# One feature unit per K tile instead of two, and feature units in pairs

### Which function is being tuned?

```python
def _softmax_kernel(x, R):
    n = jnp.sqrt(jnp.sum(x * x, axis=-1, keepdims=True))
    x = x / jnp.maximum(n, 1e-06)
    p = jnp.einsum('...d,ed->...e', x, R)                     # R: 32 x 64
    feats = jnp.concatenate([jnp.sin(p), jnp.cos(p)], axis=-1)
    return feats / math.sqrt(F)
...
k = jnp.repeat(k, H // HKV, axis=1)        # each key head serves two query heads
v = jnp.repeat(v, H // HKV, axis=1)
qp, kp = _softmax_kernel(q, rand_matrix), _softmax_kernel(k, rand_matrix)
kv = jnp.einsum('bhsf,bhsd->bsfd', kp, v)  # summed over the heads
out = jnp.einsum('bhsf,bsfd->bhsd', qp, kv)
```

### What does the change do?

A K tile has one unit, made as a Q tile's is: two matmuls, each with 64 columns of the feature matrix, write the features of the tile's two heads into 64 rows each. The features are stored once, and the attention stage loads them twice, into the two halves of the partitions, by two transfers of half the size. There are 96 units where there were 128. Units of all tiles but the last four are issued in pairs, (n - 1, n) for odd n, two slots behind the product of tile n; drains, scales, fractions, sines, spreads and stores follow the same pairs. The lags and the numbers of buffers stay.

```diff
         def units_at(g):
 
-            if 0 <= g - K_TILES - UNIT_LAG < K_TILES:
-                n = g - K_TILES - UNIT_LAG
-                return (2 * n, 2 * n + 1)
-            return (g - UNIT_LAG,) if SLOTS + UNIT_LAG <= g < ALL + UNIT_LAG else ()
+            n = tile_of(g - UNIT_LAG)
+            if n is None:
+                return ()
+            return (n,) if n >= QK - BATCH else (n - 1, n) if n % 2 else ()
...
             def spread_norms(e):
-                n = tile_of_unit(e)
-                sp.wait_ge(norm_stored, 16 * BATCH * (n // BATCH + 1))
+                sp.wait_ge(norm_stored, 16 * BATCH * (e // BATCH + 1))
                 if e >= SPREADS:
                     sp.wait_ge(frac_done, e - SPREADS + 1)
                 for half in range(2):
-                    row = 2 * (n % BATCH) + (e % 2 if e < A_UNITS else half)
-                    src = norm_scratch[n // BATCH, row:row + 1, :].to_broadcast([HEAD, TOK_BLOCK])
+                    row = 2 * (e % BATCH) + half
+                    src = norm_scratch[e // BATCH, row:row + 1, :].to_broadcast([HEAD, TOK_BLOCK])
...
             def load_k(t):
...
                 first = t % TILES * P
-                sp.dma_start(kraw[t % 2][:], feats[tile_at(t) // TILES, :, 0:KV_HEADS, first:first + P]).then_inc(k_in[t % 2], 16)
+
+                for half in range(2):
+                    src = k_feats[tile_at(t) // TILES, :, 0:KV_HEADS, first:first + P]
+                    sp.dma_start(kraw[t % 2][half * HEAD:(half + 1) * HEAD, :, :], src).then_inc(k_in[t % 2], 16)
...
             def rope(g, n):
...
                 if n >= STACKS:
-                    dve.wait_ge(p_done, units_through(n - STACKS))
+                    dve.wait_ge(p_done, n - STACKS + 1)
...
             def unit(e):
-                n = tile_of_unit(e)
-                pe.wait_ge(roped, n + 1)
+                pe.wait_ge(roped, e + 1)
                 if e >= 2:
                     pe.wait_ge(drained, e - 1)
-                if e < A_UNITS:
-                    nc.tensor.matmul(pair_ps[e % 2][:], feat_w[:], stacked[n % STACKS][e % 2][:], start=True, stop=True).then_inc(p_done, 1)
-                else:
-                    for j in range(2):
-                        rows = slice(j * HEAD, (j + 1) * HEAD)
-                        last = nc.tensor.matmul(pair_ps[e % 2][rows, :], feat_w[:, rows], stacked[n % STACKS][j][:], start=True, stop=True)
-                    last.then_inc(p_done, 1)
+                for j in range(2):
+                    rows = slice(j * HEAD, (j + 1) * HEAD)
+                    last = nc.tensor.matmul(pair_ps[e % 2][rows, :], feat_w[:, rows], stacked[e % STACKS][j][:], start=True, stop=True)
+                last.then_inc(p_done, 1)
...
-    feat_scratch = dram("feat_scratch", (blocks, KV_HEADS + HEADS // 2, P, TOK_BLOCK))
+    feat_scratch = dram("feat_scratch", (blocks, (KV_HEADS + HEADS) // 2, P, TOK_BLOCK))
```

More of the change, by code:

```diff
@@ L243, in attention_phase @@
     A_TILES = blocks * K_TILES
-    A_UNITS = 2 * A_TILES
     QK = A_TILES + blocks * Q_TILES
-    UNITS = A_UNITS + blocks * Q_TILES
     BATCH = 4
@@ L254, in attention_phase @@
     STRIP = P // BATCH
-    assert K_TILES == TILES == BATCH and Q_TILES == SLOTS and UNITS == 2 * A_UNITS and ALL % MM_BANKS == 2
+    assert K_TILES == TILES == BATCH and Q_TILES == SLOTS and ALL % MM_BANKS == 2
     tiles = tokens // P
@@ L426, in attention_phase @@
         feats = feat_scratch.rearrange("b u p n -> b p u n")
+        k_feats = feat_scratch.rearrange("b u (c d) n -> b d (u c) n", d=HEAD)
         x_rows = x.rearrange("(h n g) d -> n h g d", h=HEADS, g=GROUP // 2)
@@ L463, in column_of, with feature_of, stage_of @@
             return Q_TILES + n % K_TILES if n < A_TILES else (n - A_TILES) % Q_TILES
[L465 to L470, removed]
+        def feature_of(n):
+            return feat_scratch[place_of(block_of(n)), n % K_TILES if n < A_TILES else K_TILES + (n - A_TILES) % Q_TILES]
+        def stage_of(e):
+            return (e + STAGES - SLOTS) % STAGES
         def units_at(g):
-            if 0 <= g - K_TILES - UNIT_LAG < K_TILES:
-                n = g - K_TILES - UNIT_LAG
-                return (2 * n, 2 * n + 1)
-            return (g - UNIT_LAG,) if SLOTS + UNIT_LAG <= g < ALL + UNIT_LAG else ()
+            n = tile_of(g - UNIT_LAG)
+            if n is None:
+                return ()
+            return (n,) if n >= QK - BATCH else (n - 1, n) if n % 2 else ()
         def front_at(g):
@@ L583, in store_feature @@
                 sp.wait_ge(sin_done, e + 1)
-                dst = feat_scratch[place_of(e // SLOTS), e // A_UNITS * KV_HEADS + e % SLOTS]
-                sp.dma_start(dst, stage[e % STAGES][:]).then_inc(feat_stored[e % STAGES], 16)
+                sp.dma_start(feature_of(e), stage[stage_of(e)][:]).then_inc(feat_stored[stage_of(e)], 16)
             def stored(e):
-                sp.wait_ge(feat_stored[e % STAGES], 16 * (e // STAGES + 1))
+                sp.wait_ge(feat_stored[stage_of(e)], 16 * (e // STAGES + 1))
             def load_block(bk, parts):
                 b, pairs, groups = bk % 2, Q_TILES // TILES, GROUPS // TILES
-                for e in range(A_UNITS + bk * SLOTS, A_UNITS + (bk + 1) * SLOTS):
+                for e in range(A_TILES + bk * SLOTS, A_TILES + (bk + 1) * SLOTS):
                     stored(e)
@@ L603, in load_block @@
                     u, n = slice(part * pairs, (part + 1) * pairs), slice(part * groups, (part + 1) * groups)
-                    src = feats[blocks - 1 - bk, :, KV_HEADS + part * pairs:KV_HEADS + (part + 1) * pairs, :]
+                    src = feats[blocks - 1 - bk, :, K_TILES + part * pairs:K_TILES + (part + 1) * pairs, :]
                     sp.dma_start(qf[b][:, u, :], src).then_inc(block_in[b], 16)
@@ L610, in load_k @@
                     sp.wait_ge(turned, blocks * TILES)
-                    for e in range(A_UNITS - STAGES, A_UNITS):
+                    for e in range(A_TILES - STAGES, A_TILES):
                         stored(e)
@@ L620, in load_x @@
                     for b in (2 * t, 2 * t + 1):
-                        stored(UNITS - 1 - (UNITS - 1 - b) % STAGES)
+                        stored(QK - 1 - (stage_of(QK - 1) - b) % STAGES)
                 elif t < XR:
@@ L701, in _ @@
                     sp.wait_ge(norm_done, BATCHES)
-                    sp.wait_ge(frac_done, UNITS)
+                    sp.wait_ge(frac_done, QK)
                     sure_route.load(sp, order_masks, token_ids, count_up, SURE_AT)
@@ L730, in scale @@
                 pool.wait_ge(spread_in[e % SPREADS], 32 * (e // SPREADS + 1))
-                nc.gpsimd.tensor_tensor(stage[e % STAGES][:], stage[e % STAGES][:], spread[e % SPREADS][:], ALU.mult).then_inc(scaled, 1)
+                nc.gpsimd.tensor_tensor(stage[stage_of(e)][:], stage[stage_of(e)][:], spread[e % SPREADS][:], ALU.mult).then_inc(scaled, 1)
             def scale_of(t):
@@ L838, in fraction @@
             def fraction(e):
-                t, w = stage[e % STAGES], spread[e % SPREADS]
+                t, w = stage[stage_of(e)], spread[e % SPREADS]
                 dve.wait_ge(scaled, e + 1)
@@ L848, in late_slots @@
                 rope(ALL - 1, QK - 1)
-                dve.wait_ge(p_done, units_through(QK - 2))
+                dve.wait_ge(p_done, QK - 1)
                 for c in range(SUBS):
@@ L1029, in drain @@
                 if e >= STAGES:
-                    act.wait_ge(feat_stored[e % STAGES], 16 * (e // STAGES))
-                nc.scalar.activation(stage[e % STAGES][:], pair_ps[e % 2][:], ACT.Copy).then_inc(drained, 1)
+                    act.wait_ge(feat_stored[stage_of(e)], 16 * (e // STAGES))
+                nc.scalar.activation(stage[stage_of(e)][:], pair_ps[e % 2][:], ACT.Copy).then_inc(drained, 1)
             def sine(e):
                 act.wait_ge(frac_done, e + 1)
-                nc.scalar.activation(stage[e % STAGES][:], stage[e % STAGES][:], ACT.Sin, bias=phases[:, 1:2],
+                nc.scalar.activation(stage[stage_of(e)][:], stage[stage_of(e)][:], ACT.Sin, bias=phases[:, 1:2],
                                      scale=-TURN).then_inc(sin_done, 1)
@@ L1065, in lay_out @@
             def lay_out(t):
-                act.wait_ge(k_in[t % 2], 16 * (t // 2 + 1))
+                act.wait_ge(k_in[t % 2], 32 * (t // 2 + 1))
                 if t == 0:
@@ L1254, in output @@
                     pe.wait_ge(w_lo_done, (5 + h) * KT)
-                    pe.wait_ge(drained, UNITS - 1 + h)
+                    pe.wait_ge(drained, QK - 1 + h)
                 if t:
```

### What does the profiler show before the change?

The page is one execution under the profiler, slowest core; times in us unless marked ns, Lnnn a source line. Parts: engine busy times, 40 slices in busy tenths (PEclk is TensorE's granted clock), DMA queues, the critical chain, the costliest instruction groups (busy, mean ns, idle before and its releaser), DMA issues.

```text
span 2882.9 us, 41443 instructions
## 1 busy us (share of the span) xinstructions
PE 2778.2 (96%) x15924; PEld 2180.7 (76%) x15924; DVE 1697.5 (59%) x2507; ACT 844.0 (29%) x1114; POOL 452.1 (16%) x495
## 2 busy tenths in 40 slices
PE   7999999999999799999699999999999999999997
PEld 6777777666666688887578878888887888888885
DVE  7887876777677666669545444444464444444444
ACT  3333333334344323322331112212243112112212
POOL 1222221111111334333400010000022000000003
PEclk9999999999999899999799999999999999999998
DMA  6566534444546777675421112111135111111112
GB/s 225 186 228 226 205 118 147 135 157 149 189 143 182 201 189 181 165 181 127 142 91 44 51 44 89 44 45 51 50 102 161 44 51 51 44 48 54 44 44 59
DMA packets 225428, 337.69 MB, mean 117 GB/s; under 512 B 51648, under 2 KB 117824, under 8 KB 225280
## 3 DMA queue, kind: packets, MB, share of 16 engines
q1 hardware_dynamic: 212144, 298.42, 34.4%
q0 software_dynamic: 7952, 27.81, 3.3%
q10 hardware_dynamic: 5184, 9.44, 1.0%
HBM read 242.90 MB, written 92.70 MB: 116 GB/s over the span
## 4 chain that ended last, share of the span: by engine, by line
PE 24%; issue 23%; DMA 1%; POOL 1%; ACT 1%; DVE 0%; SPq 0%; ACTq 0%; POOLq 0%; DVEq 0%
PE f_h_ps L1852 12%; PE f_o_ps L1874 12%; DMA f_raw<-in_w 1%; DMA out_x<-f_acc,chosen 0%; POOL out_x L1500 0%; PE f_h_ps L1813 0%; ACT f_w_hi L1708 0%; DVE f_w_lo L1579 0%; POOL out_x L1546 0%; POOL f_var_eps L1478 0%; POOL f_rows L1487 0%; POOL f_rstd L1482 0%; ACT f_act_out L1717 0%; ACT f_acc L1690 0%; PE f_o_ps L203 0%
## 5 line engine op out<-in xcount | busy, mean ns | idle before, releaser
L1591 DVE TENSOR_TENSOR f_acc<-f_o_ps,f_acc 128x512 f32<-128x512 f32 x512 | 345.6, 688 | 230.0 <-PE f_o_ps L1874 229.3
L1874 PE MATMUL f_o_ps<-f_w_hi,f_h_hi 128*128 128x512 f32 x1024 | 400.3, 391 | 11.2 <-DVE f_acc L1591 9.5
L1852 PE MATMUL f_h_ps<-f_xt_hi,f_w_hi 128*128 128x512 f32 x1024 | 401.4, 392 | 3.5 <-DVE f_xt_lo L1602 3.5
L1874 PE MATMUL f_o_ps<-f_w_lo,f_h_hi 128*128 128x512 f32 x1024 | 399.3, 390 | 0.0
L1874 PE MATMUL f_o_ps<-f_w_hi,f_h_lo 128*128 128x512 f32 x1024 | 399.2, 390 | 0.0
L1852 PE MATMUL f_h_ps<-f_xt_lo,f_w_hi 128*128 128x512 f32 x1024 | 399.0, 390 | 0.0
L1852 PE MATMUL f_h_ps<-f_xt_hi,f_w_lo 128*128 128x512 f32 x1024 | 398.9, 390 | 0.0
L1708 ACT ACTIVATE f_w_hi<-f_raw 128x1024 fp32r<-128x1024 f32 x128 | 135.2, 1057 | 877.6 <-DMA f_raw<-in_w 877.5
L826 DVE SCALAR_TENSOR_TENSOR p_stacked<-p_mm,p_bias,p_cs 64x512 f32<-64x512 f32 x384 | 287.9, 750 | 138.8 <-ACT p_squares L1021 85.5
L1579 DVE TENSOR_TENSOR f_w_lo<-f_raw,f_w_hi 128x1024 fp32r<-128x1024 f32 x128 | 156.2, 1221 | 333.4 <-ACT f_w_hi L1708 333.4
L731 POOL TENSOR_TENSOR p_stage<-p_stage,p_spread 128x512 f32<-128x512 f32 x128 | 169.6, 1330 | 508.5 <-DMA p_spread<-norm_scratch 496.7
(11 more groups left out here) (244 smaller groups left out, 4495.5 us busy)
## 6 DMA issues: line engine op xcount, KB each, us to landing
f_raw<-in_w SPq DMA_DIRECT2D x128, 512.0 KB
p_spread<-norm_scratch SPq DMA_DIRECT2D x256, 128.0 KB, 3.8
feat_scratch<-p_stage SPq DMA_DIRECT2D x128, 256.0 KB, 2.9
p_xt<-in_x SPq DMA_DIRECT2D x32, 512.0 KB, 3.9
m_kraw<-feat_scratch SPq DMA_DIRECT2D x32, 512.0 KB, 8.1
m_qf<-feat_scratch SPq DMA_DIRECT2D x32, 512.0 KB, 5.6
m_xr<-in_x SPq DMA_DIRECT2D x32, 512.0 KB, 7.7
out_x<-m_xr SPq DMA_DIRECT2D x32, 512.0 KB, 4.5
```

Of the source, the lines that this page charges most:

```text
L1591: nc.vector.tensor_tensor(acc[at], o_ps[j % O_BANKS][:], acc[at], ALU.add).then_inc(added, 1)
L1852: last = nc.tensor.matmul(h_ps[b][f][:], a, w, start=(k == 0 and t == 0), stop=(k == KT - 1 and t == 2))
L1874: last = nc.tensor.matmul(o_ps[j % O_BANKS][:], a, b, start=(f == 0 and t == 0), stop=(f == FT - 1 and t == 2))
```

### What were the times without the change?

| | before |
|---|---|
| median time, us | 2888.1 (2886.75 to 2892.88) |
| profiled execution: its time, us | 2884.73 |
| profiled execution: its span, us | 2882.9 |
| TensorE matmul busy | 2778.2 us (96%) |
| VectorE busy | 1697.5 us (59%) |
| ScalarE busy | 844.0 us (29%) |
| GpSimd busy | 452.1 us (16%) |
| unit matmuls of K tiles (128*128) | 128 records, 64.8 us |
| unit matmuls of Q tiles (128*64) | 256 records, 69.0 us |

### What was expected?

TensorE was taken to bound both sweeps: 22.6 us less in the first, 9.9 in the second, 4 back for norm products, sum 28, 2 left for new waits. Forecast 2862 us, 8 times in 10 between 2853 and 2874.

### What happened to the run time?

New time over old: 0.9887, so faster.

| | before | after |
|---|---|---|
| median, us | 2887.43 (2885.58 to 2892.88) | 2855.45 (2853.32 to 2858.37) |
| ratio, 95% interval | | 0.9887 [0.9875, 0.9899] |
| span of the profiled execution, us | 2882.9 | 2856.6 |

The account below looks back on a forecast made before the run.

Parts of the forecast that it names:

- The price of a unit: TensorE's gap between product matmuls: 0.87 us full-width, 1.20 us half-width, of which 0.33 us is shape change, once per run.
- The second sweep: Q units and norms: 76.8 us of units become 66.9 us, 9.9 us less; 4 us counted back for 16 norm products.
- VectorE's relief counts only as slack: Both sweeps: work taken from VectorE, ScalarE, GpSimd and DMA engines, 32 of 128 units, counts only as slack.
- 2 us of new waits: Allowance of 2 us, since two units at once make VectorE's and GpSimd's load uneven, though units have two slots of lag.
- The rival on the slower side: TensorE waits 1.2 us in each of 46 pair slots; 55 us come back, about 2915 us; slower given 0.03.

### Why was the prediction right about the direction, and where it missed?

**The main cause, shown.** The kernel became 32 us faster (2887.43 to 2855.45 us) because TensorE, which hardly ever waits in the two projection sweeps, has less to do in them: four full-width K units of 0.87 us became one pair of half-width units of 2.07 us, and Q units that cost 1.20 us singly stand in pairs. In the first sweep VectorE had to be relieved as well, as is shown below. When TensorE was made to do each K unit's matmuls twice, and every other engine kept its relief, 26.9 us came back (2882.39 us). When the pairs of the Q units alone were put into the old kernel, it went to 2878.37 us, a ratio of 0.9972 [0.9963, 0.9982], with 7.0 us less in the second sweep.

**The price of a unit: right.** The forecast split a half-width unit into 0.87 us of matmul and 0.33 us for the change of shape, paid once for a run of units. A pair then costs 2.07 us, and the trace shows 2.07 us. A block of the first sweep was forecast to lose 4 x 0.87 - 2 x 0.33 = 2.82 us and lost 2.84 us (57.03 to 54.19 us, mean of five). That the mean agrees so closely is partly luck, since both sides hold waits: four of the five blocks took 56.7 us before, and the two quietest took 53.8 and 53.9 us after. The Trainium skill, TensorEngine Tiling (Array Packing), Tiling Modes, has a rule for this: "Changing tiling mode (not just tile) drains the TensorE". The trace agrees in so far as two half-width units that stand together cost 2.07 us and not twice 1.20 us; that a drain makes the 0.33 us is not shown by a run.

**The second sweep: right, a little low.** 9.9 us less 4 us for norm products that stand alone were forecast, 5.9 us; 7.0 us were measured from slot 68 to slot 127, chiefly since a norm product loses less than was counted: it opens a gap of 1.19 us alone and 1.00 us beside a unit, so each of them costs 0.2 us and not 0.25 us or more.

**The term that was missing: a wait between the sweeps.** This is the larger part of the miss from 26 to 32 us. Before, VectorE had the fraction of one K unit ahead of the last split of the Q weights. That fraction waited 5.55 us for GpSimd; TensorE then waited 2.69 us for the weights and ran on at half the clock, which cost some 1.5 us more (that part is chance: with only the Q units paired it waited 2.23 us there, and the clock stayed at full). The pairs move this fraction one slot later, behind the split. With single units in the changed kernel the wait was there (3.80 us), though VectorE had the small number of units; with only the last K block's four units paired it was gone, and the stretch between the sweeps fell from 55.80 to 50.09 us. So the place of the unit took the wait away, not the work that was saved. Of the 8.2 us that this stretch lost, the forecast's unit prices explain 3.5 us: six full-width units and two single half-width ones (7.6 us) became two pairs (4.1 us).

**"VectorE's relief counts only as slack": wrong.** The forecast took VectorE for free because TensorE was busy 98.9 of 100 us. The missing 1.1 us were the sign: they are two waits of 0.57 us for rows that VectorE had yet to normalise. The kernel before has six such waits, one a block (sum, times, longest, from 60 to 900 us):

```profile
PE p_turn L1130 <- DVE p_xt L794: 4.9, 6, 2.1
```

When the removed units' two VectorE operations were put back, beside the fractions of the same K tiles, 23.8 us of the 32 us went (2879.26 us): in five blocks TensorE waited 2.8 to 2.9 us for normalised rows that stood behind fractions and rotations in VectorE's order, and in four of them it then ran up to eight matmul steps at half the clock. So in the first sweep two chains were nearly equally long, and with units in pairs the gain could be had only because the change shortened both. The forecast of this part came out right by luck: the same 32 units left both engines.

**My second account of VectorE was only half right.** I then held that VectorE limits only from the fractions to the next transposes, so that work elsewhere is free. The same operations beside the V additions cost 12.4 us (2867.81 us): less, so the place counts, but not nothing. Roughly half of it is the opening, which has V products alone and ended at 53.09 us instead of 45.2 to 48.5 us; the five blocks took 5.3 us more. Whether VectorE's work spread one unit a slot, as the old kernel had it, would have cost less than in pairs was not tried.

**"2 us of new waits": the size held, the place did not.** In the sweeps there are hardly any (1.2 us at most for one set of transposes, 3.7 us from 60 us to the last product, where 4.9 us were waited before). But from the last product to the first output product of the attention stage 19.9 us pass instead of 16.9 us. All kernels with paired Q units take 19.0 to 20.4 us there, those with single ones 16.9 to 17.6 us. In the changed kernel TensorE's wait ahead of the first context product grew from 0.53 to 1.79 us: the rotation that it needs now stands behind two fractions and a split of 3.49 us in VectorE's order, where one fraction and a split of 2.38 us stood. The wait ahead of the first output product grew from 0.88 to 3.28 us: ScalarE drains the last unit only after splits of weight pieces that it waited 0.73 and 1.50 us for. Why these pieces came later was not isolated.

**The rival on the slower side did not come.** It held that every pair slot could make TensorE wait 1.2 us. Units lag their products by two slots, and no unit waited for its rotation in the two sweeps.

### What carries over to other kernels?

An engine that is 99% busy may be the longest chain, but that does not say by how much; see what fills the last 1%. Before work on a second engine is counted as free, follow its chain through the slots to the point where the first one waits for it, and ask whether that chain would still be shorter once the first is cut. On TensorE, price a matmul by the gap it opens between its neighbours, and put matmuls of an odd shape side by side so that the change of shape is paid once. When work is moved between slots of engines that run in order, look at what then stands ahead of a stage's last load or split: here one fraction's place was worth 5 to 6 us.

### What did the runs show of the hardware?

A wait of TensorE can cost more than its length: with the fractions' work done twice on VectorE, the granted clock behind a wait of 2.78 us was 0.50 of full speed, 1.2 GHz, and matmuls that start 0.23 us apart started 0.43 us apart, eight of them, which added 1.6 us. It does not always come: behind a wait of the same 2.78 us two blocks earlier in the same execution the clock stayed at 1.00, and so it did behind 2.23 us with only the Q units paired, and behind waits of up to 1.2 us in the changed kernel's blocks. The Trainium skill, TensorE: Matmul & The Clock Gate, What's actually happening, names 1.2 and 2.4 GHz as the two states; the granted clocks of 0.50 and 1.00 agree with that.

VectorE's split of two weight pieces takes 1.28 us when GpSimd rests and took 2.35 us before and 3.42 us with single units, each time while GpSimd scaled units; these scales took about 1.5 us instead of 1.3 us. So the engines seem to slow one another there. This is read from the overlap in time; how they do it was not tried, and with single units one piece was also split in the usual 0.68 us beside a scale.
